# Other quad boundaries in the last window-attention block: 2, 15 x 4 and 2 tiles instead of 16 x 4

### What is the reference?

```python
def _L3_conv_ref(x, ...):                       # x: (16, 56, 56, 96)
    xn = _layernorm(x, norm1_g, norm1_b)
    xs = jnp.roll(xn, (-ss, -ss), axis=(1, 2))              # ss = 3
    xw = xs.reshape(B, nWh, ws, nWw, ws, C).transpose(0, 1, 3, 2, 4, 5).reshape(B, nW, N, C)   # 64 windows of 49 tokens
    q, k, v = ...                                           # xw @ qkv_w + qkv_b, 6 heads of 16
    scores = jnp.einsum('bwnhd,bwmhd->bwhnm', q, k) * scale + bias      # bias: relative position and shift mask
    attn = jax.nn.softmax(scores, axis=-1)
    out = jnp.einsum('bwhnm,bwmhd->bwnhd', attn, v).reshape(B, nW, N, C) @ proj_w + proj_b
    x = shortcut + window_merge_and_roll_back(out)
    xn2 = _layernorm(x, norm2_g, norm2_b)
    h = jax.nn.gelu(xn2 @ fc1_w + fc1_b, approximate=False)             # 384 hidden channels
    return x + (h @ fc2_w + fc2_b)
```

### What does the change do?

The shape of the last block gets a first quad of 2 tiles; the quads behind it have 4, and what remains for the last is 2. The number of quads becomes 17. Where tiles were found as `TILES * j`, they are now found by `start(j)`.

```diff
-    def __init__(self, window, shift, inner_first=None):
-        self.window, self.shift = window, shift
+    def __init__(self, window, shift, inner_first=None, first_tiles=TILES):
+        self.window, self.shift, self.first_tiles = window, shift, first_tiles
         self.tokens = window * window
         self.across = SIDE // window
         self.windows = self.across ** 2
-        self.quads = -(-self.windows // TILES)
+        self.quads = 1 - (first_tiles - self.windows) // TILES
...
+    def start(self, j):
+
+        return self.first_tiles + TILES * (j - 1) if j > 0 else 0
+
     def tiles(self, j):
 
-        return min(TILES, self.windows - TILES * j)
+        return min(self.start(j + 1), self.windows) - self.start(j)
 
     def place(self, j, t):
 
-        row, col = divmod(self.order[TILES * j + t], self.across)
+        row, col = divmod(self.order[self.start(j) + t], self.across)
         return row * self.window, col * self.window
 
     def runs(self, j):
 
-        kinds = [self.kind_of_window(self.order[TILES * j + t]) for t in range(self.tiles(j))]
+        kinds = [self.kind_of_window(self.order[self.start(j) + t]) for t in range(self.tiles(j))]
...
     def tokens_of(j):
 
-        return x_all[:, TILES * j:TILES * j + shape.tiles(j), :]
+        return x_all[:, shape.start(j):shape.start(j) + shape.tiles(j), :]
...
                 sp.wait_ge(y_done, j + 1)
-                sp.dma_start(y_out[:, TILES * j:TILES * j + n, :], y[j % 2][:, 0:n, :]
+                sp.dma_start(y_out[:, shape.start(j):shape.start(j) + n, :], y[j % 2][:, 0:n, :]
                              ).then_inc(y_stored[j % 2], DMA)
...
-SWINS = {0: SwinShape(8, 4, 20), 3: SwinShape(7, 3)}
+SWINS = {0: SwinShape(8, 4, 20), 3: SwinShape(7, 3, first_tiles=2)}
```

More of the change, by code:

```diff
@@ L398, in load_x @@
         def load_x(n):
-            windows = slice(TILES * LOADS[n][0], min(TILES * LOADS[n][1], shape.windows))
+            windows = slice(shape.start(LOADS[n][0]), min(shape.start(LOADS[n][1]), shape.windows))
             sp.dma_start(x_all[:, windows, :], x_in[:, windows, :]).then_inc(x_loaded[n], DMA)
```

### What does the profiler show before the change?

How to read it: one execution, slowest core, us unless ns; L and a number is a source line. 1 busy time by engine, 2 the same in 40 slices (tenths; PEclk the granted TensorE clock), 3 DMA queues, 4 the chain that set the end, 5 groups by cost and what they waited for, 6 DMA issues and landing times.

```text
span 489.9 us, 15671 instructions; the slowest of 8 cores (486.4 to 489.9 us)
## 1 busy us (share of the span) xinstructions
PE 454.1 (93%) x6451; PEld 319.2 (65%) x6451; DVE 355.3 (73%) x1256; ACT 311.8 (64%) x534; POOL 286.7 (59%) x413
## 2 busy tenths in 40 slices
PE   5789999999997998998989788999999999999986
PEld 3466577776756775553253466777777777777874
DVE  7978677789749886323534889888888888888751
ACT  1467777777865877452452156777777777777751
POOL 5568588665536532063292359777777777766330
PEclk9899999999999999999999899999999999999997
DMA  6415700000000000052150000000000000000000
GB/s 136 129 14 120 141 5 3 3 2 1 3 1 3 3 1 2 5 136 69 51 157 1 1 3 1 15 14 16 14 14 15 14 16 14 15 14 16 14 14 25
DMA packets 15322, 14.93 MB, mean 30 GB/s; under 512 B 10160, under 2 KB 14036, under 8 KB 14932
## 3 DMA queue, kind: packets, MB, share of 16 engines
q1 hardware_dynamic: 11884, 11.08, 9.0%
q0 software_dynamic: 1536, 2.50, 2.1%
q10 hardware_dynamic: 1832, 0.37, 0.4%
HBM read 6.38 MB, written 2.41 MB: 18 GB/s over the span
## 4 chain that ended last, share of the span: by engine, by line
PE 80%; DVE 12%; POOL 3%; issue 2%; ACT 2%; DMA 1%; POOLq 0%; DVEq 0%; ACTq 0%
PE bank L564 15%; PE bank L574 11%; PE bank L424 9%; PE bank L511 7%; PE bank L521 7%; PE bank L498 5%; PE bank L486 4%; PE bank L469 4%; PE bank L540 4%; PE bank L476 4%; PE bank L1513 3%; PE bank L1163 2%; PE bank L1388 1%; DVE image L1397 1%; DVE first_row_max L914 1%
## 5 line engine op out<-in xcount | busy, mean ns | idle before, releaser
L762 POOL TENSOR_TENSOR first_prob<-first_prob,first_row_max 128x512 f32<-128x512 f32 (+1 forms) x39 | 38.6, 993 | 40.5 <-DVE first_row_max L914 40.3
L762 POOL TENSOR_TENSOR last_prob<-last_prob,last_row_max 128x392 f32<-128x392 f32 x48 | 40.6, 849 | 27.3 <-DVE last_row_max L914 27.3
L754 POOL TENSOR_TENSOR last_rstd<-last_moments,minus_half 98x8 f32<-98x8 f32 (+1 forms) x19 | 27.7, 1456 | 39.1 <-DVE last_moments L860 39.1
L564 PE MATMUL bank<-last_xn_t,last_w 128*128 128x392 f32 x96 | 42.9, 538 | 1.2 <-ACT last_xn_t L658 1.2
L754 POOL TENSOR_TENSOR first_rstd<-first_moments,minus_half 128x8 f32<-128x8 f32 (+2 forms) x17 | 22.2, 1308 | 35.6 <-DVE first_moments L860 35.6
L564 PE MATMUL bank<-first_xn_t,first_w 128*128 128x512 f32 (+1 forms) x78 | 40.2, 608 | 1.0 <-ACT first_xn_t L658 1.0
L785 POOL TENSOR_SCALAR last_xn<-last_x_all,last_moments,last_rstd 98x96 f32<-98x96 f32 x56 | 39.8, 719 | 1.5
L1614 POOL DMA_DIRECT2D conv_down<-conv_front x48 | 23.7, 502 | 27.0 <-ACT conv_front L1188 26.8
L574 PE MATMUL bank<-last_w,last_hid_t 128*98 128x96 f32 x384 | 37.3, 254 | 0.0
L574 PEld LDWEIGHTS bank<-last_w,last_hid_t 128*98 128x98 f32 x384 | 35.1, 169 | 2.2 <-issue 0.7
L658 ACT ACTIVATE last_prob_t<-bank 128x392 f32<-128x392 f32 x48 | 23.1, 505 | 21.0 <-PE bank L511 21.0
(11 more groups left out here) (219 smaller groups left out, 1182.6 us busy)
## 6 DMA issues: line engine op xcount, KB each, us to landing
conv_down<-conv_front SPq DMA_DIRECT2D x48, 50.8 KB, 2.4
conv_down<-conv_front POOLq DMA_DIRECT2D x48, 50.8 KB, 2.2
conv_w_hyper<-L_Wh SPq DMA_DIRECT2D x2, 1188.0 KB, 11.7
y<-last_y SPq DMA_DIRECT2D x16, 147.0 KB
first_x_all<-x SPq DMA_DIRECT2D x1, 1392.0 KB, 7.8
first_x_all<-x SPq DMA_DIRECT2D x1, 768.0 KB, 6.6
first_w<-L_w ACTq DMA_DIRECT2D x2, 144.0 KB
last_w<-L_w SPq DMA_DIRECT2D x2, 144.0 KB
```

The costliest lines, as they stand in the source:

```text
L564: pe.matmul(by_token(h_bank[i], n), w1[:, i * P:(i + 1) * P], xn2_t[:, 0:n, :, :], start=True, stop=True).then_inc(h_done, 1)
L754: last = pool.tensor_tensor(rstd[:, norms, 0:n], moments[:, 5, norms, 0:n], minus_half[0:TOKENS, norms, 0:n], ALU.pow)
L762: pool.tensor_tensor(logits, logits, row_max[:, s, 0:2 * n].unsqueeze(2).to_broadcast([P, 2 * n, N]), ALU.subtract).then_inc(sub_done, 1)
```

### What were the times without the change?

| | before |
|---|---|
| time, median of 3 | 492.29 us (491.5 to 493.81) |
| the profiled execution's own time | 491.95 us |
| its span, slowest core (core 1) | 489.9 us; the other cores 486.4 to 489.0 us |
| mean granted TensorE clock of that core | 0.983 |
| TensorE matmul busy | 454.1 us (93%) |
| VectorE busy | 355.3 us (73%) |
| ScalarE busy | 311.8 us (64%) |
| GpSimd busy | 286.7 us (59%) |
| chain that ended last | TensorE 80%, VectorE 12%, GpSimd 3% |

### What was expected?

The prediction took TensorE to bound the last block's middle (busy 12.00 of 12.00 us), with a serial end. Its terms, -5.3 + 1.3 + 0.5 = -3.5 us, gave 488.8 us, range 486.6 to 491.8.

### Faster or slower?

The edit hardly moved the run time (-0.38%).

| | before | after |
|---|---|---|
| time, median | 492.37 us | 490.56 us |
| ratio after to before | | 0.9962, 95% interval 0.9948 to 0.9976 |
| the profiled execution's own time | 491.95 us | 490.65 us |
| its span, slowest core | 489.9 us (core 1) | 488.8 us (core 6) |
| TensorE matmul busy | 454.1 us | 456.4 us |

What follows compares the result with a forecast made beforehand.

Steps and rivals of the forecast that it cites:

- the serial end gets 5.3 us shorter: After the last quad's attention addition, everything is serial; two tiles instead of four take about 5.3 us off the end.
- for 3.4 us off: Last quad's hidden matrices (4.29 us) and output matrices (2.46 us) both halve, taking off about 3.4 us.
- Its other part, 1.9 us: Last quad's addition, statistics, normalisation, transposes, copy and store operand shrink less than by half: 1.9 us estimated.
- what leaves the end is off the time: At the block's end, the whole 5.3 us comes off the chain that sets the end, entering the sum as -5.3.
- a tile costs TensorE the same wherever it is processed: In the last block, a tile is worth some 3 us of TensorE, wherever it is processed.
- the short last quad covers less of the norm before it, 1.3 us of waiting: One step before the end, half the attention work hiding the last full quad's norm goes: about 1.3 us new waiting.
- fixed part of one more quad, 0.5 us: Across the last block, separate norm calls in two steps and an extra quad's fixed part cost 0.5 us.
- The case in which the prediction expected a slower kernel: Short-quad steps last as long as full ones through VectorE and GpSimd chains: 12 us added, near 496 us; slower 0.10.
- the start is even: At the block's start, a two-tile quad arrives sooner but offers less work to hide later norms: counted as even.

### Why was the prediction right in its range and only half right in its reasons?

**The main cause.** The last block is counted from VectorE's first copy into x_all to the end of the span. The kernel got 1.9 us faster (ratio 0.9962, interval 0.9948 to 0.9976) because TensorE no longer ran its last quad at the lower one of its two clocks (granted clock 0.5, 1.2 GHz), and not because two short quads are less work. Before, 4 of 8 cores took 3.93 or 4.29 us for the last quad's hidden matrices; the others took 2.24 us. The last block took 217.2 to 218.8 us on the former and 215.3 to 215.5 us on the latter, and the slowest core sets the time. With the new division every core takes 215.5 to 215.9 us. The test is the old division, 16 quads of 4, with nothing added but four multiplications of ones in TensorE's 2.3 us wait ahead of the last quad's transposes: ratio 0.995 (0.9931 to 0.9969), all cores of its profile at full clock in the last quad, 215.6 us on seven of eight. The new division with such a filler (two multiplications) gave 0.9956 (0.9938 to 0.9973). Where the clock is equal, 2, 15 x 4 and 2 tiles are worth what 16 x 4 are worth: core 5, with the same clock in both profiles, took 215.5 us for the block before and after.

**The wait before, and how it varies.** Ahead of the last quad's transposes TensorE waits 2.3 us for its second norm. Over three kernels that end with a full quad and no filler (the one before, two short quads at the start, two in the middle) 13 of 24 cores lost clock in the last quad after this wait; with four multiplications of ones in it 0 of 8 did. The Trainium skill, page "TensorE: Matmul & The Clock Gate", section "HAM oscillation — how this bites in real kernels", says that waits between groups of matmuls can put the engine back to half rate, so that the next group starts slow. The trace agrees in kind: 1.00 to 0.51 after that wait, 4.29 us in place of 2.24. The waits of the kernel in that section are of 3 to 5 us; here 2.3 us were enough, on about half of the cores. Which of the cores lose it was not determined by these runs.

**Step: the serial end gets 5.3 us shorter.** The mechanism was named rightly, and this term was mis-sized. From the end of the last projection to the end of the last output's addition it was 13.2 us on the slowest core before (474.10 to 487.32), of which 2.8 were clock; at full clock, in the old division with filler, it was 10.45 us (474.11 to 484.56); after the change 6.64 us (480.07 to 486.71). So the division itself takes off 3.8 us there, not 5.3, and against a core that had lost its clock 6.6. The prediction saw the reduced clock and then halved 4.29 and 2.46 us, for 3.4 us off, as if the clock were a constant of that place; at full clock the hidden matrices go from 2.24 to 1.26 us and the output matrices from 2.09 to 1.11, 2.0 us together. Its other part, 1.9 us for the addition, the norm, the transposes and the copy, was right: 1.9 us.

**Step: what leaves the end is off the time.** This failed too, and the sum had no term for it. The 2.0 us of matrices are not gone: there are still 64 tiles, and the two that the last quad no longer holds are worked on in the first, though the prediction itself says that a tile costs TensorE the same wherever it is processed. At equal clock (core 5 of both profiles) TensorE's busy time in the block went up, from 202.7 to 204.7 us, about what an extra quad costs. What the change takes away is idle time only, 12.8 to 10.8 us: 2.2 us less behind the last projection, 0.9 less ahead of the first output, 1.1 more in between.

**Step: the short last quad covers less of the norm before it, 1.3 us of waiting.** Right: a new wait of 0.9 us ahead of the last full quad's transposes appears, and TensorE's idle time between the first output and the last projection grows by 1.1 us. With the change and filler, two cores even lost clock around this wait.

**Step: fixed part of one more quad, 0.5 us.** This failed. With the two short quads in the saturated middle the block took 217.5 us at full clock instead of 215.5: 2.0 us, four times the estimate. Nearly all kinds of TensorE's work in a short quad take more than half of a full quad's; the largest share is that of the products with the values, 0.81 us against 1.22. The case in which the prediction expected a slower kernel, a short quad's step as long as a full one's, some 12 us for the extra quad, did not come: it was 2.0 us, with TensorE busy in 119.76 of 120 us there.

**Step: the start is even.** A short first quad was counted as neither gain nor loss. With both short quads at the start and no more lower clock there than before, the block took 216.8 us: 2.0 for the quad, less 0.7 from a quicker start. With both at the end it took 216.5 us: 2.0 less 1.0. Neither end pays for the extra quad alone; one short quad at either end (the change) about breaks even, 215.5 to 215.9 us.

**The sum and the chances.** -5.3, +1.3 and +0.5 gave -3.5 us; measured was -1.9, in the range but at 0.38% inside the half per cent for which the prediction gave 0.25, not beyond it, for which it gave 0.65. By what the runs show, the change is worth about nothing at full clock, and the clock adds the gain, for which the sum had no term of its own. So that the time fell into the range was in good part luck. The clock's full size, 2.9 us between the longest blocks (218.8 us before, 215.9 us after), doesn't reach the time, since the block's start differs by core too: in the profile after the change it lies between 268.8 and 273.2 us, and the slowest core there is the one that starts last.

**Not shown.** Why the lower clock at the start of the block lasts longer on some cores than on others stays open, and so does why about half of the cores, and which, lose it at the end.

### What carries over to other kernels?

Before a piece of a serial end is halved on paper, its granted clock has to be read on every core, not only on the slowest: half of a 4.29 us group was clock, and a filler of 1.8 us in the wait ahead of it gave the same gain without touching the tiling. In a pipeline where one engine is saturated, another stage pass is not free: here splitting one quad in two cost 2.0 of 12.3 us, which the shorter end and start only paid back. And if a reordering seems to win, compare cores at full clock in both kernels; if they are equal, the gain is something else.

### What was not expected of the hardware?

A wait of 2.3 us after some 150 us of nearly unbroken work (TensorE was still busy for 2.17 us of the 4 us from 474 to 478 us, which hold most of the wait) was followed by a granted clock of 0.5 on 13 of 24 cores. On the slowest core before this cost 2.1 us in the hidden matrices (4.29 less 2.24), 0.4 us in the output matrices and 0.3 us in the transposes. A short last quad doesn't rule it out: with both short quads at the end there was still a wait of 2.1 us ahead of its transposes, two of eight cores lost clock, and the slowest ran the last hidden matrices in 2.33 us in place of 1.26. With the change and filler, two of eight lost it around waits of 0.9 and 0.6 us ahead of the last full quad's transposes and hidden matrices.
